# Batch attention pooling on 8 cores: another grouping of the rows, one matmul for the constants, another order of loads, six zero matmuls near the end

**Trace summary.** The page is one execution under the profiler, slowest core; times in us unless marked ns, Lnnn a source line. Parts: engine busy times, 40 slices in busy tenths (PEclk is TensorE's granted clock), DMA queues, the critical chain, the costliest instruction groups (busy, mean ns, idle before and its releaser), DMA issues.

```text
span 59.0 us, 1466 instructions; the slowest of 8 cores (57.2 to 59.0 us)
## 1 busy us (share of the span) xinstructions
PE 50.2 (85%) x498; PEld 34.5 (58%) x498; DVE 41.3 (70%) x211; ACT 34.0 (58%) x103; POOL 25.5 (43%) x42
## 2 busy tenths in 40 slices
PE   1970859999999999999979999997999779997910
PEld 0310838969579569669629958763555454555600
DVE  3003999807159769999978998995960894689760
ACT  0803045576939969959956739996369465433000
POOL 6001954970007899899974850580580000000000
PEclk9999999999999999999999999999999999998555
DMA  0499799999999999850000000000000000000001
GB/s 0 46 265 226 230 265 299 328 341 319 299 334 304 364 347 312 315 231 23 11 0 0 0 0 0 0 11 0 0 0 0 0 6 0 11 0 0 0 0 22
DMA packets 1735, 7.24 MB, mean 123 GB/s; under 512 B 320, under 2 KB 960, under 8 KB 1344
## 3 DMA queue, kind: packets, MB, share of 16 engines
q1 hardware_dynamic: 1440, 6.75, 37.2%
q10 hardware_dynamic: 288, 0.40, 2.4%
HBM read 7.12 MB, written 0.03 MB: 121 GB/s over the span
## 4 chain that ended last, share of the span: by engine, by line
PE 45%; POOL 20%; DMA 12%; DVE 11%; issue 4%; ACT 2%; SPq 1%; ACTq 0%; DVEq 0%; POOLq 0%
PE h_bank L422 25%; DMA x<-x_in 12%; PE w_banks L476 6%; PE s_bank L444 5%; PE s_bank L454 5%; DVE product L326 4%; POOL w_eff L188 4%; POOL w_eff L184 4%; POOL parts L210 3%; POOL less L203 3%; DVE w_eff L306 3%; POOL middle L205 3%; DVE neg_score L318 2%; POOL high L200 2%; ACT exps L260 2%
## 5 line engine op out<-in xcount | busy, mean ns | idle before, releaser
L422 PE MATMUL h_bank<-x,w_eff 128*128 128x200 f32 x128 | 28.5, 372 | 2.9 <-DMA x<-x_in 2.8
L422 PEld LDWEIGHTS h_bank<-x,w_eff 128*128 128x128 f32 x128 | 23.3, 207 | 7.4 <-issue 4.1
L241 ACT ACTIVATE relu<-h_bank,bias 128x200 f32<-128x200 f32 x64 | 22.8, 431 | 7.6 <-PE h_bank L422 7.4
L326 DVE CUSTOM_DVE_ANT_0 product<-w_banks,x 128x200 f32<-128x200 f32 x64 | 19.2, 360 | 4.2 <-PE w_banks L476 4.2
L306 DVE SCALAR_TENSOR_TENSOR w_eff<-first 128x128 f32<-128x128 f32 x18 | 8.2, 512 | 4.0 <-DMA first<-first_in 4.0
L306 DVE SCALAR_TENSOR_TENSOR w_eff<-first,w_banks 128x128 f32<-128x128 f32 x30 | 8.1, 340 | 0.0
L444 PE MATMUL s_bank<-x,x_weights 128*6 128x200 f32 x120 | 6.8, 334 | 1.1 <-DVE neg_max L318 1.1
L200 POOL TENSOR_SCALAR high<-exps,second 128x200 f32<-128x200 bf16 x6 | 2.6, 432 | 10.4 <-ACT exps L260 10.4
L260 ACT ACTIVATE exps<-neg_score,neg_max 128x200 f32<-128x200 f32 x10 | 4.6, 464 | 4.1 <-DVE neg_max L318 4.1
L454 PE MATMUL s_bank<-relu,relu_weights 128*6 128x200 f32 x120 | 6.7, 333 | 0.0
L318 DVE CUSTOM_DVE_ANT_0 neg_score<-s_bank,mask_add 128x200 f32<-128x200 f32 x9 | 3.3, 364 | 4.4 <-PE s_bank L454 2.8
(11 more groups left out here) (46 smaller groups left out, 26.3 us busy)
## 6 DMA issues: line engine op xcount, KB each, us to landing
x<-x_in SPq DMA_DIRECT2D x2, 1600.0 KB, 21.5
x<-x_in SPq DMA_DIRECT2D x1, 1200.0 KB, 15.4
x<-x_in SPq DMA_DIRECT2D x2, 400.0 KB, 8.4
x<-x_in SPq DMA_DIRECT2D x1, 800.0 KB, 10.7
x<-x_in SPq DMA_DIRECT2D x2, 200.0 KB, 5.9
mask<-mask_in ACTq DMA_DIRECT2D x1, 250.0 KB, 6.2
first<-first_in SPq DMA_DIRECT2D x1, 160.0 KB, 4.6
second<-second_in ACTq DMA_DIRECT2D x1, 142.0 KB, 4.8
```

Of the source, the lines that this page charges most:

```text
L241: done = nc.scalar.activation(relu[:, row, :], h_bank[pair % H_BANKS][:, i * TOKENS:(i + 1) * TOKENS], ACT.Relu, bias=bias[:, row:row + 1])
L326: done = nc.vector.tensor_tensor_reduce(product[:, r * QUAD + g, :], places_of(k, g)[:, r, :], x[:, row, :], scale=1.0, scalar=0.0, op0=AL ...
L422: done = nc.tensor.matmul(h_bank[pair % H_BANKS][:, i * TOKENS:(i + 1) * TOKENS], w_eff[:, row, :], x[:, row, :], start=True, stop=True)
```

**Old kernel.**

| what | before |
|---|---|
| median of 3 runs | 61.22 us |
| the profiled execution's own time | 61.05 us |
| its span (slowest of 8 cores) | 59.0 us |
| spans of the 8 cores | 57.2 to 59.0 us |
| TensorE busy | 50.2 us (85%) |
| VectorE busy | 41.3 us (70%) |
| ScalarE busy | 34.0 us (58%) |
| GpSimd busy | 25.5 us (43%) |
| chain that ended last | PE 45%, POOL 20%, DMA 12%, DVE 11%, issue 4% |
| granted TensorE clock, 54 to 59 us | 0.53 |

**Reference program.**

```python
# B, T, D, H = 512, 200, 128, 128; everything float32, mask is boolean
cand_exp = jnp.broadcast_to(candidate[:, None, :], transformer_out.shape)
att_input = jnp.concatenate([transformer_out, cand_exp, transformer_out * cand_exp], axis=-1)
h = att_input @ W1 + b1                      # W1: 384 x 128
h = jnp.where(h >= 0, h, a * h)
scores = (h @ W2 + b2)[..., 0]
scores = jnp.where(mask, scores, -jnp.inf)
weights = jax.nn.softmax(scores, axis=-1)
return jnp.einsum('bt,btd->bd', weights, transformer_out)
```

**Patch.** The 64 rows form eight groups instead of ten: one of 16 rows (four quads, spread in two halves of eight rows), five of 8, and two of 4; five groups are cut into bf16 parts instead of six, and group 5 (8 rows) and the last two are spread as float32. GpSimd builds six quads of w_eff instead of four and VectorE ten, all but two rows of them from the PSUM copy of w1a. The score constants come from one 128x128 by 128x64 matmul of ones, followed by a product with a table of places and three reductions on VectorE, instead of twelve small matmuls. w1a has a load of its own, the second load is split in two, and the mask is loaded on SyncE's queue behind the fourth block of x. The totals of the first 48 rows are spread in the middle of group 4's spread and inverted there, the other 16 at the end. Two matmuls of zeros (512 columns, bf16) stand before group 6's spread and four before group 7's. The diff, cut:

```diff
-PLACES = 2
-FULL_GROUPS, SHORT_GROUPS = 6, 4
-GROUPS = FULL_GROUPS + SHORT_GROUPS
-GROUP_QUADS = [PLACES] * FULL_GROUPS + [1] * SHORT_GROUPS
-FULL_ROWS = FULL_GROUPS * PLACES * QUAD
+PLACES = 4
+GROUP_QUADS = [4, 2, 2, 2, 2, 2, 1, 1]
+GROUPS = len(GROUP_QUADS)
 GROUP_START = [sum(GROUP_QUADS[:k]) for k in range(GROUPS)]
-CUT_GROUPS = FULL_GROUPS
+FIRST_ROWS, PAIRED_GROUPS, LAST_GROUPS = 16, 5, 2
+LAST_ROWS = ROWS - 8
+CUT_GROUPS = 5
 PARTS = 3
 USED = PARTS * PLACES
+HALF = 2
...
-POOL_QUADS = [3, 6, 9, 12]
+POOL_QUADS = [3, 6, 9, 12, 14, 15]
 DVE_QUADS = [q for q in range(QUADS) if q not in POOL_QUADS]
 SBUF_ROWS = 2
-PSUM_QUADS = [0, 1, 2, 4, 5, 7, 8, 10]
-MASK_AFTER = 2
...
+TOTALS_WITH = 4
+TOTALS_ROWS = 48
...
-FIRST = {"w1a": H, "w1c": H, "cand": ROWS}
-SECOND = {"w1b": H, "w2_row": H, "b1": 1, "w2": 1, "a": 1, "b2": 1,
-          "place": PLACES, "place_of_column": PLACES * USED, "less_high": 1, "less_middle": 1,
-          "row_at": PLACES * QUAD}
+FIRST = {"w1c": H, "cand": ROWS}
+SECOND = {"w1b": H, "b1": 1, "w2": 1, "a": 1, "b2": 1, "place": PLACES, "place_of_column": PLACES * USED,
+          "less_high": 1, "less_middle": 1, "part_0": 1}
+THIRD = {"w2_row": H, "row_at": ROWS}
...
+                if i == MASK_WITH:
+                    sp.dma_start(mask[:, :, :], mask_in).then_inc(mask_loaded, 16)
             sp.wait_ge(y_ready, 1)
...
             build_w(6)
-            masks(slice(2, 4))
+            masks(slice(2, GROUPS))
             cut(0)
             build_w(9)
             cut(1)
-            masks(slice(4, 7))
             build_w(12)
             cut(2)
+            build_w(14)
             cut(3)
-            masks(slice(7, GROUPS))
+            build_w(15)
             cut(4)
-            cut(5)
...
+            act.dma_start(w1a[:, :], w1a_in).then_inc(w1a_loaded, 16)
             act.dma_start(second[:, :], second_in).then_inc(second_loaded, 16)
-            act.dma_start(mask[:, :, :], mask_in).then_inc(mask_loaded, 16)
-            act.wait_ge(first_loaded, 16)
-            nc.scalar.copy(w1a_ps, of("w1a")).then_inc(w1a_copied, 1)
+            act.dma_start(third[:, :], third_in).then_inc(third_loaded, 16)
+            act.wait_ge(w1a_loaded, 16)
+            nc.scalar.copy(w1a_ps, w1a[:, :]).then_inc(w1a_copied, 1)
...
+            nc.scalar.activation(lin_bias[:, :], bias[:, :], ACT.Copy, scale=w2_lin[:, :]).then_inc(lin_bias_ready, 1)
+            relus(1)
+            relus(2)
             act.wait_ge(w2_scaled, 2)
             nc.scalar.activation(relu_weights[:, :, :].rearrange("p r u -> p (r u)"), of("place_of_column"), ACT.Copy,
                                  scale=w2_pos[:, :]).then_inc(w2_placed, 1)
-            relus(1)
-            relus(2)
+            for pair in range(3, 7):
+                relus(pair)
+            mask_for(0)
+            relus(7)
+            relus(8)
+            exps_of(0)
             nc.scalar.activation(ones_at[:, :, :], of("place").unsqueeze(2).to_broadcast([P, PLACES, P]), ACT.Copy
                                  ).then_inc(ones_set, 1)
-            for pair in range(3, PAIRS):
-                relus(pair)
-                quad = pair // QUAD_PAIRS
-                if pair % QUAD_PAIRS == QUAD_PAIRS - 1:
-                    if MASK_AFTER <= quad < MASK_AFTER + GROUPS:
-                        mask_for(quad - MASK_AFTER)
-                    if quad == MASK_AFTER + GROUPS:
-                        nc.scalar.activation(whole_ones_at[:, :, :],
-                                             of("place").unsqueeze(2).to_broadcast([P, PLACES, P]),
-                                             ACT.Copy).then_inc(ones_set, 1)
-                if quad <= 12 and pair % QUAD_PAIRS == QUAD_PAIRS - 1 and quad % 2 == 0 and quad >= 2:
-                    exps_of(quad // 2 - 1)
-                elif pair in (27, 29, 31):
-                    exps_of({27: 6, 29: 7, 31: 8}[pair])
-            exps_of(GROUPS - 1)
+            for k in range(1, 6):
+                relus(4 * k + 5)
+                mask_for(k)
+                relus(4 * k + 6)
+                relus(4 * k + 7)
+                if k == 4:
+                    nc.scalar.activation(whole_ones_at[:, :, :],
+                                         of("place")[:, 0:HALF].unsqueeze(2).to_broadcast([P, HALF, P]),
+                                         ACT.Copy).then_inc(ones_set, 1)
+                relus(4 * k + 8)
+                if k == 5:
+                    mask_for(6)
+                exps_of(k)
+            relus(29)
+            mask_for(7)
+            relus(30)
+            relus(31)
+            exps_of(6)
+            exps_of(7)
...
             build_w(1)
+            build_w(2)
...
-            build_w(2)
+            step = QUAD * USED
+            diagonal = x_weights[:, 0:PLACES * (step + 1)].rearrange("p (r s) -> p r s", s=step + 1)[:, :, 0:step]
+            x_weights_of(diagonal.rearrange("p r (g q u) -> p r g q u", q=PARTS, u=PLACES)[:, :, :, :, 0],
+                         of("cand")[:, 0:FIRST_ROWS].rearrange("p (r g) -> p r g", g=QUAD))
+            for r in range(HALF):
+                columns_of = x_weights[:, FIRST_ROWS * USED:LAST_ROWS * USED].rearrange(
+                    "p (k r g q u) -> p k r g q u", r=HALF, g=QUAD, q=PARTS, u=PLACES)
+                x_weights_of(columns_of[:, :, r, :, :, r], of("cand")[:, FIRST_ROWS:LAST_ROWS].rearrange(
+                    "p (k r g) -> p k r g", r=HALF, g=QUAD)[:, :, r, :])
+            columns_of = x_weights[:, LAST_ROWS * USED:ROWS * USED].rearrange("p (k g q u) -> p k g q u", g=QUAD,
+                                                                              q=PARTS, u=PLACES)
+            x_weights_of(columns_of[:, :, :, :, 0], of("cand")[:, LAST_ROWS:ROWS].rearrange("p (k g) -> p k g", g=QUAD)
+                         ).then_inc(x_weights_ready, 1)
+            dve.wait_ge(const_summed, 1)
+            nc.vector.scalar_tensor_tensor(const_at[:, :], const_ps, of("b2"), of("row_at"), ALU.add, ALU.mult
+                                           ).then_inc(const_placed, 1)
+            dve.wait_ge(const_placed, 1)
+            for groups, rows in by_group(const_at):
+                nc.vector.tensor_reduce(row_const[:, groups], rows, mybir.AxisListType.X, ALU.add
+                                        ).then_inc(const_ready, 1)
             build_w(4)
-            dve.wait_ge(const_summed, 1)
-            nc.vector.tensor_scalar(row_const[:, :], const_ps, of("b2"), None, ALU.add).then_inc(const_ready, 1)
             build_w(5)
+            build_w(7)
             mask_and_max(0)
-            for quad in (7, 8, 10):
-                build_w(quad)
-            for k, quad in ((1, 11), (2, 13), (3, 14), (4, 15)):
+            build_w(8)
+            build_w(10)
+            build_w(11)
+            build_w(13)
+            mask_and_max(1)
+            for half in range(2):
+                for g in range(QUAD):
+                    weighted_sums(0, g, half)
+            for k in range(2, 6):
                 mask_and_max(k)
+                if k == 5:
+                    dve.wait_ge(exp_ready, 5)
+                    place_totals(0, 1, 0, FIRST_ROWS)
+                    place_totals(1, 5, FIRST_ROWS, TOTALS_ROWS).then_inc(totals_placed, 1)
                 for g in range(QUAD):
+                    if k - 1 == TOTALS_WITH and g == QUAD - 1:
+                        dve.wait_ge(totals_spread, 1)
+                        dve.wait_ge(spread, spread_done(TOTALS_WITH, HALF - 1, g))
+                        nc.vector.reciprocal(inv_total[:, 0:TOTALS_ROWS], totals_ps)
                     weighted_sums(k - 1, g)
-                build_w(quad)
-            mask_and_max(5)
-            weighted_sums(4, 0)
-            weighted_sums(4, 1)
-            weighted_sums(4, 2)
             mask_and_max(6)
-            weighted_sums(4, 3)
             weighted_sums(5, 0)
             weighted_sums(5, 1)
             mask_and_max(7)
             weighted_sums(5, 2)
             weighted_sums(5, 3)
-            totals_full = totals_at[:, 0:FULL_ROWS].rearrange("p (k s) -> p k s", s=PLACES * QUAD)
-            nc.vector.tensor_tensor(totals_full, totals[:, 0:FULL_GROUPS].unsqueeze(2).to_broadcast(totals_full.shape),
-                                    of("row_at").unsqueeze(1).to_broadcast(totals_full.shape), ALU.mult)
             for g in range(QUAD):
                 weighted_sums(6, g)
-            mask_and_max(8)
+            dve.wait_ge(exp_ready, GROUPS)
+            place_totals(5, 6, TOTALS_ROWS, LAST_ROWS)
+            place_totals(6, GROUPS, LAST_ROWS, ROWS).then_inc(totals_placed, 1)
             for g in range(QUAD):
                 weighted_sums(7, g)
-            mask_and_max(9)
-            for g in range(QUAD):
-                weighted_sums(8, g)
-            dve.wait_ge(exp_ready, GROUPS)
-            totals_short = short(totals_at)
```

(185 more changed lines are left out.)

79 lines of the change are left out of this document (43 added, 36 removed).

**After the run.** Run time went up by 4.4%.

The kernel after takes 63.83 us (median of 4 runs, 63.31 to 64.11) against 61.27 us before (4 runs, 60.97 to 61.49). The ratio is 1.0436, 95% interval 1.0379 to 1.0493: slower by 4.4%. In the profiled execution, which took 63.31 us, one die had a lower granted clock than the other (0.946 against 0.965), and the ratio leaves that run out.

What follows compares the result with a forecast made beforehand. The prediction took TensorE to bound the kernel, with VectorE binding in the tail. Its terms (-1.1, -1.1, -1.0, +1.2, +0.2 us) summed to -1.8 us, giving 59.4 us, with 57.8 to 60.9 us holding it 8 times in 10.

Steps and rivals of the forecast that it cites:

- The start: Before the first score products: mask no longer ahead of x, TensorE starts and reaches full pace sooner; estimated -1.1 us.
- The two waits for a maximum of scores: TensorE's waits in the short groups, 1.1 us, should go with pairs of the next quads between them; -1.1 us.
- pairs of the next quads: Hidden matmuls put between the short groups' waits for a maximum, to remove those waits; -1.1 us, no cost counted.
- Two new waits: On TensorE: first spread waits for VectorE's forty built rows, group 4's spread for the totals; about +1.2 us together.
- Two groups fewer: Fewer issue gaps and one set of small constant matmuls less; about -1.0 us, an estimate.
- The end: Tail: zero matmuls restore the last spreads' pace, but VectorE binds with sixteen sums, a maximum and totals; +0.2 us.
- should give that back: At the end: zero matmuls recover the last eight spreads' slow clock, 1.54 us against 0.62 us before.
- The strongest way to the slower side: Forty built rows and 16-row group's cut late, TensorE idles some 3 us at first spread, start gains nothing; 62.2 us.
- chance of 0.06 for slower: Whole kernel: chance 0.06 of slower, beside 0.83 for faster by over 1% and 0.11 for within 1%.
- sum of five terms: Whole kernel: start -1.1, maximum waits -1.1, fewer groups -1.0, new waits +1.2, tail +0.2; sum -1.8 us.

Runs made afterwards that it cites:

- all three edits: Changed kernel without zero matmuls, score products together in groups 1 to 5, all totals spread at the end; 60.57 us, ratio 0.9954.

**Why the prediction was wrong.**

The prediction was 59.4 us, faster by 1.8 us; the kernel took 63.83 us, slower by 2.6 us. The main cause of the loss is the new order on TensorE, which adds about 4 us behind a start that is 1.4 us sooner: four matmuls of zeros that the last result waits for, products of x put between the hidden matmuls, a wait for the softmax totals in the middle, and a spread of eight rows that comes late. From the first score product to the output product it took 45.38 us instead of 41.47 us (mean of eight cores), 3.9 us more, and runs give it back in three pieces: 0.9 us without the six zero matmuls (44.45 us); another 1.9 us when besides them the score products stand together again and the totals are spread at the end (42.58 us, and 60.57 us as a whole, against 60.84 us for the kernel before on the same chip); and 1.2 us when, with only the zeros left out, the spread of the last eight-row group goes one pair earlier (43.25 us instead of 44.45 us). That this piece would add to the 1.9 us wasn't run, and how the 1.9 us divide between the products and the totals isn't settled: with either edit alone, zeros left in, the kernel was no faster (64.03 and 64.28 us).

Point by point:

- The start: the forecast took the mask out of the way of x and expected TensorE to start sooner and to reach its full pace sooner, -1.1 us together. The first score product came 1.4 us sooner in the mean (12.92 instead of 14.34 us). The first half is right: the first hidden matmul began at 5.47 instead of 6.77 us. The second is not: from there to the first score product it took 7.44 us against 7.57 us. The size is partly luck, as in six profiles of kernels with the new start the mark lay between 12.76 and 13.92 us. On six cores the first hidden matmul now waits for VectorE's w_eff (1.2 to 1.5 us), where it had waited for x on six before. Which of the loads gained the time was not tested.
- The two waits for a maximum of scores, -1.1 us: gone, as forecast.
- To remove those waits, hidden matmuls ("pairs of the next quads") go between the score products: here a step was missing. The forecast counted what lies between two score products as a way to hide a wait, and no price for it. A turn of eight rows rose from 4.66 to 5.22 us, five turns by 2.8 us. With the products together again (zeros left in) the turns of the last three groups were as short as before (4.67 us, apart from the totals), but around the first two the new order waited elsewhere, and the middle, from the first to the last score product, fell by 1.4 us only. The Trainium skill, TensorEngine Tiling (Array Packing), Key Properties, says that changing the tiling mode drains TensorE. The trace agrees in sign: the score products go to quadrants of 32 columns and the hidden ones to the whole array, and of the 0.56 us that a turn grew by, 0.16 us is a wait for a relu and 0.4 us came with the two added changes between them. No run here takes the drain apart from the other gaps.
- Two new waits, +1.2 us: one was not there. The first spread did not wait for VectorE to have built forty rows. The other was larger: TensorE waited 0.80 us for the placed totals and then did a matmul for them; that group's turn took 6.60 us against 5.22 us, and the middle lost 1.4 us when the totals went to the end.
- Two groups fewer, -1.0 us: not confirmed. By difference (+1.9 us, less 2.8 and 1.4, plus 1.6 us of waits that went, 1.1 for a maximum and 0.5 for the parts) -0.7 us is left in the middle; with the 1.4 us that the products gave back in a run in place of the 2.8 us it is +0.7 us. With zeros, products and totals all undone, the middle was 36.67 us, 0.5 us below the kernel before, though 1.6 us of waits had gone.
- The end, +0.2 us: it was +2.0 us, and this is the largest miss. The forecast said that the zero matmuls "should give that back", and summed the end as VectorE's work alone. But the zeros are work of the engine that the last spread waits for: 1.04 us at full clock, 1.40 to 1.64 us on cores 0, 1 and 7, while VectorE idled 0.8 to 1.8 us. Without them the end fell by 0.9 us. Nor was there as much to give back as forecast: in the kernel before, the clock had fallen before the last spread was done on three cores of eight only, where it took 1.54 us, against 1.11 us at full clock on the other five. The second part is the spread of eight rows right before the last score product. The forecast saw the sixteen sums of VectorE behind it but not that VectorE would idle 1.7 us for the spread itself; one pair earlier, middle and end lost 1.2 us.
- The strongest way to the slower side was that forty built rows and the cut of the 16-row group come late. It gave 62.2 us, 1.6 us below the measured time, and by a mechanism that is not in the trace; the real ones were the order of the products, the totals, the zeros and the late spread.

The chance of 0.06 for slower was too small for a sum of five terms, three of them estimates, on an engine without slack.

**What to carry to other kernels.**

Where one engine binds, count each change of kind in its order as a cost, and read it by the start times of a full turn: two halves of a block are not each half of its time. Matmuls that keep a clock up are work on the engine that the next result waits for: four of 512 columns took 1.0 us at full clock and 1.9 us at half, and in both kernels here the end was shorter without them (5.38 against 6.29 us, 4.28 against 4.72 us). They belong, if anywhere, where the engine would idle anyway. When an edit takes time from the middle and the total doesn't move, look at the end before calling the middle slack: here two edits gave 1.4 us each in the middle and no gain in the total while the zeros stood behind them; with the zeros gone as well the three gave 3.3 us.

**What the runs showed of the hardware.**

On every core of every kernel here the granted clock of TensorE fell near the end from 1.00 (2.4 GHz) to 0.50 (1.2 GHz), and stayed there. Whether that costs anything hangs on where the last matmul is. The times of the fall are worked out from the mean clock of windows of one microsecond. In the kernel before it fell at 52.6 to 56.2 us, on five of eight cores after the last matmul. In the kernel after it fell at 55.2 to 56.5 us, and at 53.1 to 56.9 us without the zeros. With the zeros in and the score products together it fell at 52.8 to 55.5 us, with the totals at the end at 52.2 to 55.3 us. So the cores of one kernel differ more than most kernels do.

With all three edits it fell at 50.1 to 51.5 us on six cores. On core 0 of that kernel TensorE had finished its last hidden matmul at 47.1 us and then did score products and spreads that use two rows of the array, with gaps of 0.4 us at most; the clock fell at 50.7 us (same columns as below):

```profile
48.00:49.00 1.00, 0.94 (x20) 0.29 (x12) 0.51 (x3) 0.35 (x2) 0.00 (x0) 1.00 0.06 16
49.00:50.00 1.00, 0.70 (x3) 0.51 (x4) 1.00 (x9) 0.00 (x0) 0.00 (x0) 1.00 0.00 0
50.00:51.00 1.00, 0.74 (x3) 0.43 (x3) 1.00 (x9) 0.56 (x2) 0.00 (x0) 0.86 0.02 8
```

No run keeps the gaps apart from the kind of matmul as the reason. On core 3 of the kernel after, in windows (busy us and count of TensorE, its weight loads, VectorE, ScalarE, GpSimd; then the clock), it fell in the microsecond in which TensorE did its last matmul:

```profile
53.00:54.00 1.00, 0.74 (x4) 0.35 (x3) 1.00 (x9) 0.34 (x2) 0.00 (x0) 1.00 0.00 0
54.00:55.00 1.00, 1.00 (x5) 0.53 (x6) 1.00 (x9) 0.00 (x0) 0.00 (x0) 1.00 0.00 0
55.00:56.00 1.00, 1.00 (x12) 0.34 (x10) 0.31 (x4) 0.00 (x0) 0.00 (x0) 1.00 0.00 0
56.00:57.00 1.00, 0.40 (x6) 0.29 (x2) 0.91 (x7) 0.00 (x0) 0.00 (x0) 0.70 0.00 0
```

The same six zeros, put into the kernel before, held the clock past the last matmul on all eight cores; in the kernel after they held it for the last spread on three cores only. Why it differs between cores that run the same program stays open.
